# Layer 0 of a relational graph network: sums of x rows for 256 nodes inside the product stage, and the count builder spread over layer 0

## The diff under test

Layer 0 no longer uses the counts for its first 256 nodes. These nodes are cut into 16 windows of 16 nodes. For each window, GpSimd gathers rows of x, VectorE makes one-hot matrices of the 16 x 8 pairs of node and relation, TensorE sums them into 128 rows, and these are turned into agg, which now holds both tiles. This work is laid into the product stage from tile FIRST_X = 49 - 37 = 12 on: XPARTS cuts the 16 windows into 37 parts, and each part goes with one tile. On TensorE the part's sums come first, then the turning of the next tile and the products of its own. On ScalarE the part's rows are named first, then the turned tile is copied, a tile of x is requested, and the product banks are emptied. The four groups of dense items fall out of layer 0, where only the two `sum_tile` items stay.

The builder is spread: 17 windows of layer 0 (MANY) build two stages each and 30 build one, a stage being BATCH = 2 units; a window's quads are cut into as many parts as it has units, and one unit is built ahead of each. Four stages and eight one-hot slots are held where there were two of each. The one-hot of the sums is made with an added base column in place of a slice of a long row of numbers. The plan has further rows for the x windows, and the copy of x into htab[0] is gone. Layers 1 and 2 keep their dense groups.

```diff
-BATCH = 4
+BATCH = 2
 STAGE = BATCH * PAIR
+STAGES_HELD = 4
+HOTS = 8
 GROUP = 64
 BLOCK = 7
 NEAR = 4
 BPLAN = 4
+XNODES = 16
+XWINDOWS = KT * P // XNODES
+XPARTS = (8, 4, 4) + 8 * (2,) + 5 * (1,)
...
+    MANY = (UNITS - BATCH * (T - KT)) // BATCH
+    ROW_X = T + 1
+    PLANS = T + 1 + XWINDOWS + 1
+    FIRST_X = T - sum(XPARTS)
 
     def runs(l):
 
 
         made, s = [], 0
         if l == 0:
-            made.append(("build", None, 0, BUILDERS))
-            s = BUILDERS
+            for j in range(KT):
+                made.append(("tile", j, j, j + 1))
+            made.append(("build", 2, KT, KT + MANY))
+            made.append(("build", 1, KT + MANY, T))
+            return made
...
+        def cut(eng, first, end, i, parts):
+
+            if i == 0:
+                return first
+            if i == parts:
+                return end
+            return eng.snap(((first * (parts - i) + end * i) >> parts.bit_length()) << 1)
...
+            def gather(table, before, end):
+                with pool.Fori(0, end, PAIRS) as s:
+                    quads = pool.snap((before + s) >> 1)
                     for i in range(SLOTS):
                         if i % 4 == 0:
                             pool.wait_ge(rows_ready, quads + (i // 4 + 1))
                             pool.nop(nofuse=True)
                         pool.indirect_dma_start(
-                            out=gath[:, i, :], out_offset=None, in_=yrow[l % 2],
+                            out=gath[:, i, :], out_offset=None, in_=table,
                             in_offset=bass.IndirectOffsetOnAxis(ap=rowslot[:, i:i + 1], axis=0),
                         ).then_inc(gathered[i], 16)
+
+            gather(x, 0, x_total)
+            for l in range(L):
+
+                pool.wait_ge(y_stored[0], 16 * T * (l + 1))
+                pool.wait_ge(y_stored[1], 16 * T * (l + 1))
+                gather(yrow[l % 2], x_total + total * l, total)
...
+            n = FIRST_X
+            for w in range(XWINDOWS):
+                first, end, chunk, twice = x_window(act, w)
+                new = planned(act, ROW_X + w, 4, 0, MOST_X)
+                used = act.snap(twice + 2)
+                for i in range(XPARTS[w]):
+                    with act.Fori(cut(act, new, end, i, XPARTS[w]), cut(act, new, end, i + 1, XPARTS[w]), 2) as g:
+                        act.wait_ge(slots_free, g + used)
+                        nc.scalar.copy(rowslot[:, ds((g & (PAIRS - 2)) * 2, 4)],
+                                       xrow_t[:, column((chunk + (g - first)) * 2, 4)]).then_inc(rows_ready, 1)
+                    if n + 1 < T:
+                        h_t_copy(n + 1, (n + 1) % 2)
+                    if n + 3 < T:
+                        rows = min(P, N - (n + 3) * P)
+                        act.dma_start(xin[0:rows, (n + 3) % 2, :],
+                                      x[(n + 3) * P:(n + 3) * P + rows, :]).then_inc(x_in[(n + 3) % 2], 16)
+                    y_take(n)
+                    n += 1
...
-            def flush(s):
-                for k in range(2):
-                    act.wait_ge(count_taken, s * (2 * BATCH) + ((k + 1) * BATCH + 1))
-                    act.dma_start(atab[ds(s * (2 * P) + k * P, P), :], stage[k]).then_inc(flushed[k], 16)
+            def flush(s, many):
+
+                w = stages_before(s) if many is None else many * (s - KT) + (2 - many) * MANY
+                stages = many or (2 if s - KT < MANY else 1)
+                if not isinstance(w, int) or w > 0:
+                    act.wait_ge(flushed, w * 16)
+                act.wait_ge(count_taken, (w + stages) * BATCH + 1)
+                for k in range(stages):
+                    held = (w + k) % STAGES_HELD if isinstance(w, int) else act.snap((w + k) & (STAGES_HELD - 1))
+                    act.dma_start(atab[ds((w + k) * P, P), :].rearrange("p (a c) -> p a c", a=1),
+                                  stage[:, ds(held, 1), :, :].rearrange("p a t s -> p a (t s)")).then_inc(flushed, 16)
...
+            def quad(g, first, chunk, used, row, given):
+
+                c = dve.snap((chunk + (g - first)) * 2)
+                wanted = [dve.snap(g + used + j) for j in range(2)]
+                of = [c, dve.snap(c + 2)]
+                for j in range(2):
+                    dve.wait_ge(slots_free, wanted[j])
+                    V.scalar_tensor_tensor(hot[:, 2 * j:2 * j + 2, :],
+                                           node_no[:, :].unsqueeze(1).broadcast_to([P, 2, P]),
+                                           base[:, ds(row, 1)],
+                                           given[:, column(of[j], 2)].unsqueeze(2).broadcast_to([P, 2, P]),
+                                           ALU.add, ALU.is_equal).then_inc(hot_ready, 1)
+
+            def take_turned(w):
+                dve.wait_ge(xsum_turned, w + 1)
+                t, at = w * XNODES // P, w * XNODES % P
+                V.tensor_copy(agg[:, t, :, :, at:at + XNODES],
+                              ps_x[:, 0:KD * P].rearrange("p (k n r) -> p k r n", k=KD, r=R)).then_inc(xagg_ready, 1)
+
+            for w in range(XWINDOWS):
+                first, end, chunk, twice = x_window(dve, w)
+                used = dve.snap(twice + (PAIRS - 1))
+                for i in range(XPARTS[w]):
+                    with dve.Fori(cut(dve, first, end, i, XPARTS[w]), cut(dve, first, end, i + 1, XPARTS[w]), 2) as g:
+                        quad(g, first, chunk, used, w, seg_t)
+                    if i == 0 and w:
+                        take_turned(w - 1)
+                dve.wait_ge(xsum_ready, w + 1)
+                V.tensor_copy(xsum[:, :], acc[:, 0:D]).then_inc(xsum_taken, 1)
+            take_turned(XWINDOWS - 1)
...
+                for i in range(parts):
+                    if builders:
+                        builders[i][0]()
+                    with dve.Fori(cut(dve, second, end, i, parts), cut(dve, second, end, i + 1, parts), 2) as g:
+                        quad(g, first, chunk, used, t, dst_t)
+                    if builders:
+                        builders[i][1]()
...
+            def count_units(s, stages):
+
+
+                w = stages * (s - KT) + (2 - stages) * MANY
+                if not isinstance(w, int):
+                    w = dve.snap(w)
+                units = []
+                for k in range(stages * BATCH):
+                    u = w * BATCH + k if isinstance(w, int) else dve.snap(w * BATCH + k)
+                    units.append((u, unit(dve, u, 0, 0, C), unit(dve, u, 1, 1, CP), unit(dve, u, 2, 0, UNITS * CP)))
+
+                def hots(k):
+                    u, chunk, many, past = units[k]
                     with dve.Fori(0, many) as i:
                         turn = dve.snap((past + i) * 2)
                         c = dve.snap(chunk + i * 2)
                         for j in range(2):
                             at = dve.snap(c + j)
+                            slot = dve.snap((turn & (HOTS - 2)) + j)
                             dve.wait_ge(hot_free, turn + (j + 1))
-                            V.tensor_scalar(low_hot[:, j, :], iota_16[:, 0:P], low_t[:, column(at, 1)], None,
-                                            ALU.is_equal)
-                            V.tensor_scalar(key_hot[:, j, :], iota_16[:, :], unit_key[:, ds(u, 1)],
+                            V.tensor_scalar(flat(low_hot[:, ds(slot, 1), :]), iota_16[:, 0:P],
+                                            low_t[:, column(at, 1)], None, ALU.is_equal)
+                            V.tensor_scalar(flat(key_hot[:, ds(slot, 1), :]), iota_16[:, :], unit_key[:, ds(u, 1)],
                                             key_t[:, column(at, 1)], ALU.add, ALU.is_equal).then_inc(pair_ready, 1)
+
+                def keep(k):
+                    u = units[k][0]
+                    if k == 0 and (not isinstance(s, int) or s - 2 >= KT):
+                        dve.wait_ge(flushed, (stages_before(s - 1) if isinstance(s, int) else w - stages) * 16)
                     dve.wait_ge(count_ready, u + 1)
-                    seg = dve.snap((u & (BATCH - 1)) * (PAIR * R))
+                    held = (w + k // BATCH) % STAGES_HELD
+                    if not isinstance(held, int):
+                        held = dve.snap((w + k // BATCH) & (STAGES_HELD - 1))
                     for d in range(PAIR):
-                        made = V.tensor_copy(into[:, :, ds(seg + d * R, R)],
+                        seg = (k % BATCH * PAIR + d) * R
+                        made = V.tensor_copy(stage[:, ds(held, 1), :, seg:seg + R].rearrange("p a t s -> p (a t) s"),
                                              ps_count[d][:, 0:COUNT].rearrange("p (t r) -> p t r", r=R))
                     made.then_inc(count_taken, 1)
+
+                return [(lambda k=k: hots(k), lambda k=k: keep(k)) for k in range(stages * BATCH)]
...
+            def quad(g, before, step):
+                at = pe.snap((g & (PAIRS - 2)) * (2 * D))
```

(115 more changed lines are left out.)

362 lines of the change are left out of this document (175 added, 187 removed).

## The computation

```python
def _rgcn_layer(x, W, root, bias, src, dst, seg):
    agg = segment_sum(x[src], seg, num_segments=8 * 6250)      # seg = edge_type * 6250 + dst
    return einsum('rnd,rde->ne', agg.reshape(8, 6250, 256), W) + x @ root + bias

h = x                                                          # 6250 x 256, f32
for l in range(2):
    h = relu(_rgcn_layer(h, weights[l], roots[l], biases[l], src, dst, seg))
h = sigmoid(_rgcn_layer(h, weights[2], roots[2], biases[2], src, dst, seg))
return layernorm(x + h)
```

## Baseline

| | |
|---|---|
| median of 3 runs | 6473.97 us (6472.68 to 6480.09) |
| profiled execution | 6474.81 us, span 6472.6 us |
| TensorE (PE) busy | 5342.5 us, 83% |
| GpSimd (POOL) busy | 3610.2 us, 56% |
| VectorE (DVE) busy | 2036.0 us, 31% |
| ScalarE (ACT) busy | 491.2 us, 8% |
| mean granted TensorE clock | 0.869 |
| HBM read, written | 770.28 MB, 250.46 MB |

### Profiler output for the unedited kernel

The page is one execution under the profiler, slowest core; times in us unless marked ns, Lnnn a source line. Parts: engine busy times, 40 slices in busy tenths (PEclk is TensorE's granted clock), DMA queues, the critical chain, the costliest instruction groups (busy, mean ns, idle before and its releaser), DMA issues.

```text
span 6472.6 us, 91504 instructions
## 1 busy us (share of the span) xinstructions
PE 5342.5 (83%) x16370; PEld 2965.0 (46%) x16371; DVE 2036.0 (31%) x4897; ACT 491.2 (8%) x1426; POOL 3610.2 (56%) x3752
## 2 busy tenths in 40 slices
PE   8987777667666999999778999998886778799666
PEld 4442333323223555555445555555554445455444
DVE  3005444444443333323222232324431222222233
ACT  2330000000000000000000000000000001111111
POOL 0005444433332765654677767657767777677676
PEclk9996666766676999999889999999997889999877
DMA  4453232323233765665455666665554555566343
GB/s 154 161 177 95 84 119 87 116 91 104 86 106 107 220 216 189 217 210 172 138 165 179 191 201 209 217 195 162 168 158 141 161 161 181 172 209 212 115 120 110
DMA packets 569714, 1015.47 MB, mean 157 GB/s; under 512 B 80010, under 2 KB 407852, under 8 KB 565420
## 3 DMA queue, kind: packets, MB, share of 16 engines
q0 software_dynamic: 179712, 490.97, 26.1%
q10 hardware_dynamic: 370104, 500.99, 22.6%
q1 hardware_dynamic: 19828, 22.70, 1.2%
HBM read 770.28 MB, written 250.46 MB: 158 GB/s over the span
## 4 chain that ended last, share of the span: by engine, by line
PE 51%; POOL 22%; issue 13%; DVEq 5%; DVE 4%; DMA 2%; ACTq 1%; ACT 1%; POOLq 0%; SPq 0%
POOL gath L428 22%; PE bank L1037 18%; PE bank L959 14%; PE bank L1089 11%; PE bank L1068 5%; DVEq L319 3%; DVE key_hot L837 2%; DMA gath<-ytab,rowslot 2%; PE bank L1072 1%; PE bank L964 1%; DVEq L835 1%; DVE dense L842 1%; ACT ystage L448 0%; ACTq L307 0%; DVE low_hot L835 0%
## 5 line engine op out<-in xcount | busy, mean ns | idle before, releaser
L428 POOL DMA_INDIRECT gath<-ytab,rowslot x3744 | 3602.9, 962 | 2839.9 <-issue 1570.3
L1037 PE MATMUL bank<-gath,hot 128*128 x8568 | 2386.4, 430 | 489.7 <-SPq L404 428.7
L1037 PEld LDWEIGHTS bank<-gath,hot 128*128 128x128 f32 x8568 | 1729.1, 212 | 1114.6 <-issue 859.4
L770 DVE TENSOR_TENSOR hot<-node_no,dst_t 128x256 f32 (+1 forms) x2142 | 900.7, 426 | 1934.3 <-PE bank L1037 1839.8
L959 PE MATMUL bank<-w_sb,h_t 128*128 128x512 f32 x2352 | 1050.4, 600 | 58.1 <-ACT rstage L453 29.8
L1089 PE MATMUL bank<-dense 128*128 128x512 f32 x2352 | 1056.4, 603 | 34.0 <-DMA dense<-htab 34.0
L959 PEld LDWEIGHTS bank<-w_sb,h_t 128*128 128x128 f32 x2352 | 442.0, 191 | 597.7 <-issue 577.4
L1089 PEld LDWEIGHTS bank<-dense 128*128 128x128 f32 x2352 | 444.8, 193 | 554.7 <-issue 507.8
L1068 PE MATMUL bank<-key_hot,low_hot 128*128 128x392 bf16 x1136 | 410.3, 506 | 273.4 <-DVE key_hot L837 271.6
L493 ACT COPY rowslot<-rows_t x936 | 181.0, 193 | 5121.8 <-PE bank L1037 3917.8
L810 DVE COPY ystage<-bank 128x512 f32<-128x512 f32 x392 | 268.0, 689 | 406.8 <-PE bank L959 406.0
(11 more groups left out here) (147 smaller groups left out, 941.5 us busy)
## 6 DMA issues: line engine op xcount, KB each, us to landing
ytab<-ystage ACTq DMA_DIRECT2D x294, 512.0 KB
dense<-atab ACTq DMA_DIRECT2D x84, 1024.0 KB
dense<-atab ACTq DMA_DIRECT2D x84, 768.0 KB, 5.2
gath<-ytab,rowslot POOLq DMA_INDIRECT x3744, 2.8
atab<-dense ACTq DMA_DIRECT2D x32, 1568.0 KB
dense<-htab ACTq DMA_DIRECT2D x84, 512.0 KB
dense<-htab ACTq DMA_DIRECT2D x84, 384.0 KB, 6.0
rtab<-rstage ACTq DMA_DIRECT2D x147, 128.0 KB
```

The costliest lines, as they stand in the source:

```text
L428: pool.indirect_dma_start(out=gath[:, i, :], out_offset=None, in_=yrow[l % 2], in_offset=bass.IndirectOffsetOnAxis(ap=rowslot[:, i:i + 1], ...
L770: V.tensor_tensor(hot[:, 2 * j:2 * j + 2, :], node_no[:, ds(nodes, P)].unsqueeze(1).broadcast_to([P, 2, P]), dst_t[:, column(of[j], 2)].un ...
L1037: made = mm(acc[:, 0:D], lhsT=hot[:, i, :], rhs=gath_flat[:, ds(of[i], D)], start=False, stop=False)
```

## A guess before measuring

It took alternating gathers and products to bound the product stage, and put a gather floor of 1560 us under layer 0; 6474 - 670 + 805 = 6609 us, predicted as 6600 us, range 6370 to 6820, slower 0.66.

## Timing with the edit

The kernel now needs 4.6% more time.

| | before | after |
|---|---|---|
| median | 6475.58 us (4 runs) | 6774.66 us (4 runs) |
| ratio to before | | 1.0459, 95% interval 1.0441 to 1.0477: slower |
| span of the profiled execution | 6472.6 us | 6772.0 us |

The kernel became 299 us slower, in the direction that was forecast, but by far more than the 126 us from 6474 to 6600 us (135 us by the sum of the prediction, 6609 us).

What follows compares the result with a forecast made beforehand.

Steps and rivals of the forecast that it cites:

- The prediction's step on the product stage: Product stage, last 37 tiles: gathers and products take turns, 1150 us in place of 345 us, 805 us more.
- The fixed time of a part: Product stage: 17.3 us for each of 37 parts (3.5 landing, 2.5 last sums, 9.3 tile, 2 copies and naming), beside the gathers.
- the share of the clock: Product stage: TensorE idle near half the time brings the builder stretch's clock, adding some 110 us to 1040 us.
- the gain in layer 0: Layer 0 loses its dense part (352 us) and its builder is spread: about 1900 us, 670 us less.
- The prediction's base: New layer 0 built from layer 1's 1778 us; old layer 0 taken as 490 to 3062 us, 2572 us.
- The 170 us: New layer 0: some 170 us added for opening and closing matmuls and short waits on VectorE.
- The strongest way to the other side: Product stage keeps a high clock (1040 us), spread builder brings layer 0 to 1750 us: 6350 us; faster overall had 0.29.

## Looking back

### Why the direction was right and the size wrong

**The main cause of the slowdown: in the product stage, gathers and products took turns.** ScalarE named a part's rows only after it had emptied the previous tile's root product, and TensorE began the products of that part's tile only after the part's sums. So GpSimd was idle during the products and TensorE during the gathers, and the product stage grew by 671 us, while layer 0 lost only 385 us. With only the order on TensorE swapped, products first, the stretch from the first gather of x to the first gather of layer 0 took 539 us in place of 998 us and the kernel 6310.7 us, 2.5% faster than before the change. With TensorE's order kept and only the row names given one part ahead, the stretch took 708 us and the kernel 6486.3 us, level with before. So the sign of the outcome hangs on that one order. The x sums themselves cost about 210 us: with the swap the stage took 555 us from 145 us on, where it had taken 345 us without them.

**The prediction's step on the product stage was right as a mechanism, and 134 us too large.** It said that gathers and products alternate, worked out 17.3 us beside 5.0 us per four gathers for each of the 37 parts, and put 110 us on top for a lower clock: 805 us more than before, where 671 us were measured. The clock did fall, to 0.78, but it cost less than 110 us where it counts. In 18 of the 37 parts the last eight matmuls of the sums, for which the products wait, took 3.4 to 3.8 us in place of the 1.99 us of the other parts, and five runs of products took 0.3 to 1.0 us longer: some 34 us in all, an estimate from these rows. The fixed time of a part was too large too. GpSimd waited 742.7 us for names, 159.9 us of it once at the start, so 16.2 us in each of the 36 gaps between parts, with the slow matmuls in it; the prediction had 17.3 us at full clock and 20.3 us with the share of the clock. In one part read from the trace, the transposes, products and root products lasted 8.2 us (from 624.4 to 632.6 us) where 9.3 us were put in, and the last sums began 2.1 us after the end of the last gather where 3.5 us were put in.

The clock did not slow everything. It fell to 0.78 over the stage, but in most parts the run of 16 product matmuls came through at 7.03 us, where one took 7.10 us in the kernel before (TensorE's groups in the stage of the changed kernel, then with the order swapped; busy us, mean ns):

```profile
L1174 PE MATMUL bank<-gath,hot 128*128 x760 | 272.7, 521 | 413.6 <-SPq L458 413.6
L1103 PE MATMUL bank<-w_sb,h_t 128*128 128x512 f32 x592 | 264.5, 600 | 0.0
```

```profile
L1103 PE MATMUL bank<-w_sb,h_t 128*128 128x512 f32 x576 | 253.3, 593 | 1.0 <-issue 1.0
L1174 PE MATMUL bank<-gath,hot 128*128 x760 | 191.6, 396 | 35.4 <-SPq L458 31.5 <-DVE hot L869 1.6 <-issue 0.2
```

It is the sums, which TensorE starts out of its idle time, that were slow: 521 ns in place of 396 ns, 81 us in all. Only those of them that the products wait for are in the 34 us above. Granted clocks of 0.78 and 0.98 are means over the two levels of 1.2 and 2.4 GHz. The Trainium skill, "TensorE: Matmul & The Clock Gate", section "What's actually happening", says that the clock gate goes by how busy the engine has been of late and falls to the lower level when it idles; the trace agrees, with the slow matmuls behind the waits of up to 15.2 us and the fast ones in the long run.

**The step that failed is the gain in layer 0: 670 us were forecast and 385 us came.** The prediction built the new layer 0 from layer 1, which has no builder, plus the builder's matmuls and 170 us for opening and closing matmuls and short waits, 1900 us in all; it took 2240 us. The term left out is the loads of plan rows: the builder loads three numbers for each of its 128 units on VectorE and two on TensorE, 384 and 256 loads at about 0.7 us each from one to the next. The kernel before made the same loads, one unit at a time; VectorE stood 294 us at them, and TensorE waited 272 us for count one-hots and 131 us for the count banks. The change makes all of a window's loads together, on VectorE ahead of the last window's sums and the product banks, on TensorE ahead of the opening matmul. So those waits nearly went, 45 us being left of the 272 us, and in their place TensorE stood 266 us before the opening matmul and 175 us for the product banks, 441 us in the 47 windows. With the loads left out on both engines (the counts then come from the wrong edges, at nearly the same amount of work, 290 chunk pairs in place of 284) layer 0 took 1839 us and the kernel 6377.3 us, 397 us less.

The prediction's base was off as well. It took 1778 us for layer 1 and 2572 us for the old layer 0, with the border at 3062 us; the last gather of layer 0 came at 3115 us, which makes them 1715 us and 2625 us. Its own sum with 1715 us gives 1833 us, close to the 1839 us without the loads and 407 us below the 2240 us measured. The 170 us were an assumption, for which no row was given and which no run measured by itself.

The errors partly cancelled: 134 us too much for the product stage, 285 us too much gain in layer 0, and 14 us in layer 1 that had no term. That the forecast time came within 3% of the measured one is in part luck; of the change itself, 299 us, the prediction had 126 us.

**VectorE's loads seem to bind, not TensorE's.** Moving only VectorE's loads behind the product banks gained 111 us. Moving TensorE's as well, so that they ran beside its matmuls, made the kernel 31 us slower than that, and TensorE then waited 419 us for VectorE's one-hots of the counts in place of 190 us. So the 266 us seen as "issue" (idle time for which no semaphore was waited) on TensorE were not a cost of their own; VectorE was at its loads beside them. Leaving the loads out on VectorE alone was not tried, nor why hiding TensorE's cost 31 us. The Trainium skill, "DMA: Bandwidth & Descriptors", section "Latency and other measured facts", gives a `tensor_load` a floor of about 600 ns. Here the load's own row is 0.30 us, half of that, so the floor does not hold for the row; it is 0.72 us from one to the next on VectorE, with two register operations and an assert between them.

**The small term.** Layer 1 grew by 14 us. VectorE's one-hot with an added base column takes 487 ns in place of 426 ns; whether that is the reason was not tested.

**The strongest way to the other side** that the prediction named, a clock that stays high and a layer 0 of 1750 us, did not happen: the clock was 0.78 in the product stage, and in layer 0 it was 0.84 and not the 0.95 of layer 1. Without the loads, with 243 us of idle time on TensorE in layer 0 in place of 542 us, it was 0.95.

### What to carry to other kernels

When two kinds of work share one loop, write down for each engine what it must have finished before the other kind may start. If the names of a gather wait for the products and the products wait for the gather's sums, the two add up, however idle the engines are; one order swapped on one engine was worth 464 us here. Count the register loads of a loop that is driven by a plan in memory, and look at what stands behind them in the program: they are not in the busy time of any engine, only in its "issue" time. Moving them on one engine can gain nothing while another engine is held by its own: here TensorE's 266 us of idle time came back as waits for VectorE. And when a layer is built from its neighbour, ask what the neighbour does not do at all, and cut both at the same event.

### What the runs showed of the hardware that was not expected

Loading one number of a plan into a register took VectorE's sequencer 0.72 us and TensorE's 0.77 us from one to the next, with the two register operations and the assert that go with it, more than twice the 0.30 us of the load's own row, and held up what stands behind it in the program. The granted clock acted on the matmuls that follow idle time and nearly left a long run behind them alone: a mean of 0.78 over the product stage went with 521 ns for the sums in place of 396 ns, and with 600 ns for the products in place of 593 ns. A mean clock says little until it is known which matmuls ran at the lower level.
